# Node stages in quads of four blocks, another order on ScalarE in the harmonic layer, and nine turns of inner rows moved between the passes

### What is the reference?

```python
h = relu(layernorm(x)); x = x + L0(h, edge_attr_3)    # harmonic: sum of h[src] * Y(edge) into dst, @ W + b
h = relu(layernorm(x)); x = x + L1(h)                 # attention, 4 heads, softmax over the edges of src, mean of heads
h = relu(layernorm(x)); x = x + L2(h, edge_attr_32)   # gating, below
h = relu(layernorm(x)); x = x + L3(h, edge_attr_32)   # edge-conditioned messages, 6 rounds with a GRU
# L2: h1 = relu(h @ W1a + b1a) @ W2a + b2a ; h2 = relu(h @ W1b + b1b) @ W2b + b2b
#     s = sigmoid(edge_attr_32); both directions: sum of s / (1e-7 + segment_sum(s)) * h2[nbr]
#     x + relu(layernorm(h1 + aggregate))
# L3 starts with: out = relu(h @ lin0_w.T + lin0_b), eh = relu(e_feat @ en1_w.T + en1_b)
```

### What does the change do?

- load_and_prepare: w2in is loaded four times, one copy under the other (128 partitions); wa and lin become block-diagonal matrices of four blocks, cleared and filled by DVE.
- project_nodes (sc, li): no copy by POOL. 13 quads of four blocks each are transposed as [128, 128], in four banks; ACT copies a bank; one matmul for each quad with K = 128 against the block-diagonal weights; the banks are pipelined. Nothing is looped.
- harmonic layer: ACT copies the turned attributes before one_hot_away.
- k.spare = (1, 1, 1, 1, 3, 2): nine of the 101 inner-row turns leave the attention layer. One goes to the end of the harmonic layer, one into sc, one into attention_tables, one to the end of attention_maxima, three into attention_output and two into node_networks. The buffers (k.inner) and their semaphores live throughout. In the attention layer SP's loop has nine bodies of eleven turns, the last of each without inner loads, and two more turns; POOL scatters 92 turns. POOL's wait for all scatters moves to the end of node_networks.
- attention_output: two buffers for each tile, weighing runs two groups ahead, PE's product of a group follows the transposes of the next, nothing is looped.
- node_networks: only the second network, in 12 units of four blocks and one of a single block, out of transposed quads in k.flat. A unit takes the rows j * 32 to j * 32 + 31 of four quads and of w2in.
- gating layer: the first network's 13 units run inside the first pass, 12 pieces, one after every eight turns; the turn loops of ACT, PE and DVE are cut there.

```diff
             for n, s in enumerate("ab"):
-                load(k.w2in[:, n, :], a[f"L2_gnn_W1{s}"])
+                for j in range(NEAR):
+                    load(k.w2in[j * D:(j + 1) * D, n, :], a[f"L2_gnn_W1{s}"])
...
+            for diagonal in (k.wa, k.lin):
+                step(v.memset(diagonal[:, :, :], 0.0))
+            for j in range(NEAR):
+                step(v.tensor_copy(k.wa[j * D:(j + 1) * D, j, :], wa[:, :]))
...
-            step(v.tensor_copy(k.lin[:, :], tp[0:D, 3, 0:D]))
+            for j in range(NEAR):
+                step(v.tensor_copy(k.lin[j * D:(j + 1) * D, j, :], tp[0:D, 3, 0:D]))
...
+def quads(k):
+    return [(c, min(NEAR, k.NB - NEAR * c)) for c in range((k.NB + NEAR - 1) // NEAR)]
...
+        flat = sb("flat", [P, len(QUADS) * P])
+        turned_ps, product = pb("turned_ps", [P, banks * 512]), pb("product", [P, banks * 512])
...
+            def multiply(t):
+                pe.wait_ge(flattened, t + 1)
+                for u, (c, n) in enumerate(QUADS[t * BANK:(t + 1) * BANK]):
+                    at = t * 512 + u * NEAR * width
+                    last = nc.tensor.matmul(product[:, at:at + n * width], flat[0:n * D, c * P:(c + 1) * P],
+                                            rhs[0:n * D, 0:n, :].rearrange("p j w -> p (j w)"), start=True, stop=True)
+                last.then_inc(multiplied, 1)
+
+            for t in range(banks):
+                for c, n in QUADS[t * BANK:(t + 1) * BANK]:
+                    last = nc.tensor.transpose(turned_ps[0:n * D, c * P:(c + 1) * P],
+                                               src[:, c * NEAR:c * NEAR + n, :].rearrange("p j f -> p (j f)"), k.ident[:, :])
                 last.then_inc(turned, 1)
+                if t:
+                    multiply(t - 1)
+            multiply(banks - 1)
...
+            for i in range(k.spare[0]):
+                for q in range(Q):
+                    sp.wait_ge(stored[q], 16 * (i + 2))
+                    load_inner(k, sp, i, q, first=i == 0)
...
             def turn(i, last=False):
                 for q in range(Q):
                     c = i * Q + q
+                    act.wait_ge(flipped, c + 1)
+                    nc.scalar.activation(turned[q % 2][0:D, :], turned_ps[:, :], ACT.Copy).then_inc(flat, 1)
                     act.wait_ge(free, c + 1)
                     one_hot_away(k, s, c, hot[q], near)
-                    act.wait_ge(flipped, c + 1)
-                    nc.scalar.activation(turned[q % 2][0:D, :], turned_ps[:, :], ACT.Copy).then_inc(flat, 1)
                     act.wait_ge(near, c + 1)
...
+def load_inner(k, sp, i, q, first=False):
+    c = i * Q + q
+    if not first:
+        sp.wait_ge(k.scattered[q], i * (16 * U))
+    sp.dma_start(k.inner[q][:, :, 0:EH], k.hid_dram[:, bass.ds(c * (U * EH), U * EH)].rearrange("p (u f) -> p u f", u=U)
+                 ).then_inc(k.inner_in[q], 16)
+    sp.dma_start(k.inner[q][:, :, EH:EROW], k.tail_dram[:, bass.ds(c * (U * TAIL), U * TAIL)].rearrange("p (u f) -> p u f", u=U)
+                 ).then_inc(k.inner_in[q], 16)
+def scatter_inner(k, pool, i):
+    for q in range(Q):
+        pool.wait_ge(k.inner_in[q], i * 32 + 32)
+        pool.sem_inc(k.scattering, 1)
+        for u in range(U):
+            to = k.inner[q][:, u, E_TO:E_TO + 1].bitcast(I32)
+            k.nc.gpsimd.indirect_dma_start(k.fine_rows, bass.IndirectOffsetOnAxis(ap=to, axis=0),
+                                           k.inner[q][:, u, :], None).then_inc(k.scattered[q], 16)
+def spare_turns(k, place):
+    first = sum(k.spare[:place]) if place < 4 else k.TURNS - sum(k.spare[place:])
+    return range(first, first + k.spare[place])
...
             sp.dma_start(rows_of(k.near_table), table[:, :, :]).then_inc(stored, 16)
+            for i in spare_turns(k, 2):
+                for q in range(Q):
+                    load_inner(k, sp, i, q)
             sp.wait_ge(stored, 16)
...
+            with sp.Fori(0, AWAY) as b:
+                for x in range(SPAN - 1):
+                    turn(b * SPAN + x, b * (SPAN - 1) + (x + EARLY))
+                turn(b * SPAN + (SPAN - 1))
+            for i in range(AWAY * SPAN, k.TURNS):
+                turn(i, i - AWAY + EARLY)
...
+            each_turn(pool, EARLY, k.TURNS - LATE, lambda i: scatter_inner(k, pool, i))
...
+            weigh(0)
+            weigh(1)
+            for g in range(k.NG):
+                if g + 2 < k.NG:
+                    weigh(g + 2)
+                add(g)
...
+def network_units(k):
+    WIDE = 4
+    full = k.NB // (NEAR * WIDE)
+    units = [(j, [NEAR * (WIDE * t + c) + j for c in range(WIDE)]) for t in range(full) for j in range(NEAR)]
+    rest = [(b % NEAR, [b]) for b in range(full * NEAR * WIDE, k.NB)]
+    return units + rest
+def network_nodes(to, blocks):
+    return to[:, blocks[0]:blocks[-1] + 1:NEAR, :]
+def network_inner(k, ps, flat, n, unit):
+    j, blocks = unit
+    c = blocks[0] // NEAR
+    return k.nc.tensor.matmul(ps[:, 0:len(blocks) * P], k.w2in[j * D:(j + 1) * D, n, :],
+                              flat[j * D:(j + 1) * D, c * P:(c + len(blocks)) * P], start=True, stop=True, tile_position=(j * D, 0))
+def network_outer(k, ps, inner, n, unit):
+    for u in range(len(unit[1])):
+        last = k.nc.tensor.matmul(ps[:, u * D:(u + 1) * D], inner[:, u * P:(u + 1) * P], k.w2out[:, n, :], start=True, stop=True)
+    return last
...
+            for x, unit in enumerate(units):
+                pe.wait_ge(flattened, unit[1][0] // (NEAR * BANK) + 1)
+                if x >= 2:
+                    pe.wait_ge(made, x - 1)
+                network_inner(k, inner_ps[x % 2], k.flat, 1, unit).then_inc(hidden, 1)
+                if x:
+                    outer(x - 1)
+            outer(len(units) - 1)
...
+            for i in spare_turns(k, 5):
+                for q in range(Q):
+                    load_inner(k, sp, i, q)
+            sp.wait_ge(taken, len(units))
+            sp.dma_start(rows_of(k.second_table), second[:, :, :]).then_inc(stored, 16)
...
+        def turns_between(engine, s, first, turn, piece, later=0):
+            at = first
+            for n, inside in enumerate(pieces if s == 0 else ()):
+                end = (n + 1) * PIECE + later
+                each_turn(engine, at, end, turn)
+                for x in inside:
+                    piece(x, inside[-1])
+                at = end
+            each_turn(engine, at, k.TURNS, turn)
...
+            def multiply(x, _):
+                network_inner(k, inner_ps, k.flat, 0, units[x]).then_inc(hidden, 1)
+                pe.wait_ge(inner_made, x + 1)
+                if x and [x] != pieces[-1][1:]:
+                    pe.wait_ge(taken, x)
+                network_outer(k, outer_ps[:, outer_at(x)], inner, 0, units[x]).then_inc(done, 1)
...
+            k.spare = (1, 1, 1, 1, 3, 2)
```

More of the change, by code:

```diff
@@ L1075, in _ @@
         @block.scalar
         def _(act):
[L1077 to L1081, removed]
+            for t in range(banks):
+                act.wait_ge(turned, t + 1)
+                rows = min(P, (k.NB - t * BANK * NEAR) * D)
+                at = slice(t * BANK * P, min((t + 1) * BANK, len(QUADS)) * P)
+                nc.scalar.activation(flat[0:rows, at], turned_ps[0:rows, at], ACT.Copy).then_inc(flattened, 1)
@@ L1085, in _ @@
             step = Steps(dve, steps)
[L1086 to L1105, removed]
+            for t in range(banks):
+                dve.wait_ge(multiplied, t + 1)
+                at = slice(t * BANK * NEAR, min((t + 1) * BANK * NEAR, k.NB))
+                there = product[:, t * 512:t * 512 + (at.stop - at.start) * width]
+                sink(nc.vector, step, at, there.rearrange("p (j w) -> p j w", w=width))
+        if place is not None:
+            @block.sync
+            def _(sp):
+                for i in spare_turns(k, place):
+                    for q in range(Q):
+                        load_inner(k, sp, i, q)
+            @block.gpsimd
+            def _(pool):
+                for i in spare_turns(k, place):
+                    scatter_inner(k, pool, i)
 def gather_all(k, pool, s, free, copied, passed, started, index, table, into, landed, base, before=0, written=None, indices=None):
@@ L1827, in _, with multiply @@
         def _(pe):
-            with pe.Fori(0, k.NG) as g:
+            def multiply(g):
+                pe.wait_ge(flattened, g + 1)
+                if g >= 2:
+                    pe.wait_ge(added, g - 1)
+                for j in range(G):
+                    last = nc.tensor.matmul(product[g % 2][:, j * D:(j + 1) * D], flat[g % 2][:, j * P:(j + 1) * P], k.w1[:, :],
+                                            start=True, stop=True)
+                last.then_inc(multiplied, 1)
+            for g in range(k.NG):
@@ new lines, in _ @@
+        @block.scalar
+        def _(act):
+            for t in range(banks):
+                act.wait_ge(turned, t + 1)
+                rows = min(P, (k.NB - t * BANK * NEAR) * D)
```

(14 more changed lines are left out.)

265 lines of the change are left out of this document (128 added, 137 removed).

### What does the profiler show before the change?

One profiled execution on the slowest core, in us unless ns is written; L12 is line 12 of the kernel. 1 busy time (PEld: TensorE's weight loads), 2 busy tenths in 40 slices (PEclk: granted clock), 3 DMA queues, 4 the chain that ended last, 5 costly groups with the idle time before them and its releaser, 6 DMA issues. The chain is left out here.

```text
span 27475.0 us, 550610 instructions
## 1 busy us (share of the span) xinstructions
PE 16950.8 (62%) x127548; PEld 14089.8 (51%) x127549; DVE 13569.5 (49%) x35418; ACT 10252.3 (37%) x24621; POOL 19970.1 (73%) x21441
## 2 busy tenths in 40 slices
PE   1010625887777776433333577777777777778777
PEld 0000304775223776333333577677677677677677
DVE  8202335887998555122222455455455455455455
ACT  0000003554333444333333344444444444444444
POOL 4777777775776776677777677777777777777776
PEclk6555655555999666555555799899899899899899
DMA  3113126888112443111211222222222222222222
GB/s 124 29 48 96 27 36 176 258 257 163 29 29 40 125 125 105 23 26 26 26 26 26 53 69 69 66 69 69 66 69 69 66 69 69 66 69 67 68 69 65
DMA packets 3124509, 2078.16 MB, mean 76 GB/s; under 512 B 2037027, under 2 KB 2626117, under 8 KB 3116263
## 3 DMA queue, kind: packets, MB, share of 16 engines
q1 hardware_dynamic: 2077064, 1025.08, 16.0%
q0 software_dynamic: 736448, 837.95, 12.7%
q10 hardware_dynamic: 309664, 203.36, 2.4%
HBM read 1645.31 MB, written 419.35 MB: 75 GB/s over the span
## 5 line engine op out<-in xcount | busy, mean ns | idle before, releaser
L2183 POOL DMA_INDIRECT e_got<-round_table,e_ring x9384 | 8970.4, 956 | 3137.2 <-issue 3002.4
L2434 DVE SCALAR_TENSOR_TENSOR e_spread<-e_ring,e_nodes,e_got 128x128 f32 x18816 | 5526.6, 353 | 5656.7 <-SPq L2149 3054.9
L2316 PE MATMUL e_outer_ps<-e_ring,e_spread 128*128 x37632 | 5697.1, 299 | 2837.8 <-DVE e_spread L2434 2770.6
L2316 PEld LDWEIGHTS e_outer_ps<-e_ring,e_spread 128*128 128x128 f32 x37632 | 5023.9, 208 | 3387.3 <-issue 3385.2
L2211 ACT ACTIVATE e_outer<-e_outer_ps 128x516 f32<-128x516 f32 x4704 | 2828.4, 601 | 6573.9 <-PE e_outer_ps L2316 6497.2
L1129 POOL DMA_INDIRECT g_got<-second_table,g_index x3232 | 3081.3, 953 | 931.6 <-issue 742.6
L1996 PE MATMUL g_sums<-g_load,g_hot 128*128 128x64 f32 x6464 | 1567.1, 424 | 2561.6 <-DVEq L2028 2539.7
L2327 PE MATMUL e_turn_ps<-ident,e_outer 128*128 128x128 f32 x18816 | 3043.0, 288 | 0.0
L1996 PEld LDWEIGHTS g_sums<-g_load,g_hot 128*128 128x128 f32 x6464 | 1438.9, 328 | 2689.8 <-issue 2667.4
L2222 ACT ACTIVATE e_turned<-e_turn_ps 128x512 f32<-128x512 f32 x4704 | 2785.4, 592 | 76.4 <-PE e_turn_ps L2327 67.1
L2327 PEld LDWEIGHTS e_turn_ps<-ident,e_outer 128*128 128x128 f32 x18816 | 2414.0, 151 | 0.4
(11 more groups left out here) (426 smaller groups left out, 23573.8 us busy)
## 6 DMA issues: line engine op xcount, KB each, us to landing
e_ring<-edges_by_node SPq DMA_DIRECT2D x2346, 272.0 KB
e_got<-round_table,e_ring POOLq DMA_INDIRECT x9384
edge_hidden<-h_hidden ACTq DMA_DIRECT2D x404, 256.0 KB, 4.0
a_inner<-edge_hidden SPq DMA_DIRECT2D x404, 256.0 KB
g_got<-second_table,g_index POOLq DMA_INDIRECT x3232, 2.3
edges_by_dst<-pad ACTq DMA_DIRECT2D x16, 2020.0 KB, 36.5
edges_by_src<-pad ACTq DMA_DIRECT2D x16, 2020.0 KB, 50.5
f_big<-edges_by_dst SPq DMA_DIRECT2D x16, 2020.0 KB
```

The source lines that it names most:

```text
L2183: g_.indirect_dma_start(got[:, u, :], None, k.round_table, bass.IndirectOffsetOnAxis(ap=index, axis=0)).then_inc(landed[q], 16)
L2316: last = t_.matmul(outer_ps[:, to:to + FULL], spread[n % 4][:, x, :], ring[:, bass.ds(at[x], 1), 0:FULL].rearrange("p a f -> p (a f)"), st ...
L2434: last = v.scalar_tensor_tensor(spread[n % 4][:, x, :].rearrange("p (j i) -> p j i", j=NEAR), ends.unsqueeze(2).to_broadcast(wide), nodes[ ...
```

### How fast was the old version?

| | us |
|---|---|
| median of 3 runs (27460.13 to 27521.31) | 27464.16 |
| profiled execution, own time | 27476.8 |
| its span | 27475.0 |
| busy: POOL | 19970.1 |
| busy: PE | 16950.8 |
| busy: DVE | 13569.5 |
| busy: ACT | 10252.3 |

### Faster or slower?

New time over old: 0.9863, so faster.

The changed kernel took 27088.67 us (27087.56 to 27133.3, 4 runs) against 27462.15 for the one before (4 runs): ratio 0.9863, interval 0.9846 to 0.988, 373.5 us less. Measured again beside other kernels it was 27138.5 against 27524.2, ratio 0.9861 (0.9845 to 0.9878). The forecast was 27112, 352 less.

A forecast was written before the change was run, and what follows sets the result against it. POOL's indirect DMAs were taken to bound the attention and gating passes, a PE–ACT round trip the harmonic layer. Terms 5 - 139 + 78 + 0 - 182 - 18 - 72 + 5 - 29 = -352 gave 27112 us, range 27020 to 27295.

The forecast's parts named there:

- Harmonic order: Harmonic layer: with ScalarE's copy first, a chunk takes 5.15 us, saving 139 us (between 0 and 166).
- Rival A: Harmonic layer keeps its pace, being held by transfers: total 27251 us; chance 0.15.
- Three early turns: Harmonic end, sc and tables: spare turns' loads queue behind key_words, adding 78 us before the maxima pass.
- Rival C: Early spare turns' loads don't queue behind key_words: their cost is 22 us instead of 78, total 27056; chance 0.08.
- Attention layer: Attention layer: POOL does 92 turns of 20.27 us, nine fewer, saving 182 us (bounds 120 and 185).
- rival B: Attention layer gains nothing, as each turn without inner loads lets POOL run dry: +182, total 27294 us; chance 0.09.
- Output and nodes: Attention output saves 18 us, with POOL's three turns setting its end; node networks save 72, down to 58.
- Rival D: Every scatter beside DVE work is held for all of the DVE operation: 28 us more, total 27140; chance 0.05.
- Gating: Gating's first pass: the first network's units behind 12 breaks of its turns cost 5 us in all (0 to 60).
- Rival E: Gating's breaks cost 34 us each, 408 in all, making the kernel slower at 27515; chance 0.04.
- li and preparation: li, pipelined, saves 29 us (25 to 31); preparation's extra loads and DVE steps add 5.

The follow-up runs named there:

- e1: The kernel before with one edit: ScalarE copies the turned attributes ahead of the away activations; ratio 0.9941 to the kernel before.
- e2: The changed kernel without spare turns at the harmonic end, in sc and in the tables; ratio 0.9852 to the kernel before.
- e3: The changed kernel with the inner-row loads of the three early spare turns issued from ScalarE's queue instead of SyncE's; ratio 0.9835 to the kernel before.
- e10: The changed kernel without the first network in the gating layer (h1 stays zero), a single execution; 380.2 us less than the kernel before.

### Why was the prediction right?

- *Harmonic order.* The mechanism was right, the term too small: -154.5 for -139. I had added 0.07 a chunk for pauses; at 5.11 a chunk, 0.03 over the 5.08 I had from gating, they cost less than half of that. Rival A (transfers) is out: e1 has the old transfers and gains 152, and the DMA share rose to 0.92 with the faster pace.
- *Three early turns.* +85.1 for +78, by the steps named: landing of key_words, three turns of 20, loads and seams. The seam into sc took 6.2 and not 2, and 4.5 passed between the last scatter and the first gather, for which the sum had nothing; the tables' steps came out as worked out. Rival C is out, shown by e2 and e3. What I hadn't drawn from my own figures is that the three turns are a loss: 85 paid for 61.
- *Attention layer.* -176.5 for -182: 92 turns of 20.32, not 20.27; the empty turns of SyncE starved nothing (rival B is out).
- *Output and nodes.* -23.8 for -18: I gave 8 to scatters held up beside vector work, and they took 4. Rival D's sum is out (it added 30 to this stage), but not all of its mechanism: scatters are held beside wide operations with two inputs, and only some 1 us is lost beside all the others. The row that I priced it from, the gather of 3.84 at 6735.00, ran beside a second operation as well, a copy of 1.70 at 6737.02. The node networks, -71.7 for -72: units of 3.85, not 3.58, and a shorter start, so that two errors cancel.
- *Gating.* +8.7 for +5, but this confirms nothing: the stretch took 4176.5 with the old gating in e1 and 4173.1 here, and e10 gives no price for the breaks. Rival E is out.
- *li and preparation.* li gained 33.5 for 29, a little beyond its bound of 31. Preparation came out at +5.8 for +5, which is no more than its difference from trace to trace.

The errors of the terms add to -8.4, and the stretches not touched bring +17.0, which makes +8.5 in the spans (-343.5 for -352); in the medians it is -21.5. Single terms were off by up to 15.5 and partly cancelled, so the nearness of the total is in part luck; why spans and medians differ by 30 is open.

### What carries over to other kernels?

A long load of small pieces (here 16 bytes each) can hold up everything behind it in its issuing engine's queue, and taking one victim out hands the wait to the next (store, inner loads, m_of_tile): look for all of them, or cut the load up and put the pieces between the others. Work moved into an idle stretch of an engine is only free if its loads can also get there in that stretch. Where two engines wait for each other in turn, the order of two instructions on one of them can be worth more than moving work between stages: here 152 us, against some 65 that the nine moved turns left (176.5, less 85 in the seam and 26 in the output stage).

### What did the runs show of the hardware?

The issue of a DMA can itself stand for 105 us (6462.96) behind a long load of small pieces on the same queue. In the eleven traces that load key_words in one go, the next long issue on SyncE, whatever it was (store, inner load, m_of_tile), stood until 1.2 to 2.4 us before key_words landed. ScalarE's queue passes it: in e3 the same inner loads were issued there in 0.4 to 2.8 us each. Scatters from POOL ran at 0.96 beside the landing key_words (46 of 48 in e3), at 3.25 to 4.03 beside VectorE's scans and at 1.52 to 2.34 beside its TENSOR_TENSORs of 1.79, but at 0.96 beside a TENSOR_REDUCE of 1.78.
